# VectorE takes the products of token, turn, key/query and projection behind the next maximum

### What does this kernel compute?

```python
def reference(x, W_tok, b_tok, Wk, Wq, Wv, Wp, bp, w1, b1, w2, b2, wr, br):   # x: 8 x 750 x 256, all fp32
    h = einsum('btd,od->bto', concat([x[:, o:o + 744] for o in (0, 3, 6)], -1), W_tok) + b_tok   # 8 x 744 x 256
    n = layernorm(h)
    k, q, v = heads(n @ Wk.T), heads(n @ Wq.T), heads(n @ Wv.T)                # 16 heads of 16
    att = softmax(where(causal, q @ k.T / 4, -inf))
    h = h + merge(att @ v) @ Wp.T + bp
    n = layernorm(h)
    logits = n @ wr + br                                                       # 4 experts, the top 2 are taken
    gates, idx = softmax(top2(logits)), top2_index(logits)
    y = gelu(n @ w1[e] + b1[e]) @ w2[e] + b2[e]                                # for every expert e, 256 -> 1024 -> 256
    c = gelu(b1[e]) @ w2[e] + b2[e]
    return h + sum_k gates[k] * (y[idx[k]] - c[idx[k]] + sum_e c[e])
```

### Which lines change?

In the eight batches, VectorE alone walks the list in another order. An event of token, turn, key/query or projection is held until the next maximum event has been emitted and stands right behind it. All other events of VectorE, and the order of every other engine, stay as they are.

```diff
+def behind_max(events):
+    held = []
+    for e in events:
+        if e[0] in ("tok", "turn", "qk", "proj"):
+            held.append(e)
+            continue
+        yield e
+        if e[0] == "mx":
+            yield from held
+            held = []
+    yield from held
...
-def over_batches(eng, emit):
+def over_batches(eng, emit, order=iter):
     emit(front_events(), 0, 0)
     for b in range(NB):
-        emit(bank_in_turn(body_events(b == 0, b == NB - 1)), b, b + 1)
+        emit(order(bank_in_turn(body_events(b == 0, b == NB - 1))), b, b + 1)
...
-            over_batches(dve, emit)
+            over_batches(dve, emit, behind_max)
```

### Where does the old version spend its time?

One profiled execution on the slowest core, in us unless ns is written; L12 is line 12 of the kernel. 1 busy time (PEld: TensorE's weight loads), 2 busy tenths in 40 slices (PEclk: granted clock), 3 DMA queues, 4 the chain that ended last, 5 costly groups with the idle time before them and its releaser, 6 DMA issues.

```text
span 1679.3 us, 33288 instructions
## 1 busy us (share of the span) xinstructions
PE 1505.8 (90%) x10648; PEld 1177.2 (70%) x10648; DVE 1060.4 (63%) x3397; ACT 747.0 (44%) x1560; POOL 831.7 (50%) x928
## 2 busy tenths in 40 slices
PE   6698998997998988989988878899999999999997
PEld 5475575564664754755745426889999999999997
DVE  2466777686677687677776732755565555555553
ACT  1126645554565455456455541433333333333332
POOL 5315436646446457457364351355645444444444
PEclk9679999998998999999999878999999999999999
DMA  3613636636536456457266872555564554564560
GB/s 112 159 50 111 146 105 167 158 102 167 135 112 166 126 145 161 125 150 165 80 171 163 243 214 93 172 167 188 190 211 169 175 199 168 171 211 155 168 207 30
DMA packets 167548, 256.24 MB, mean 153 GB/s; under 512 B 31060, under 2 KB 98574, under 8 KB 167376
## 3 DMA queue, kind: packets, MB, share of 16 engines
q1 hardware_dynamic: 108816, 166.66, 34.4%
q10 hardware_dynamic: 34944, 50.34, 10.0%
q0 software_dynamic: 23616, 37.12, 7.8%
HBM read 173.92 MB, written 75.29 MB: 148 GB/s over the span
## 4 chain that ended last, share of the span: by engine, by line
PE 61%; issue 12%; DVE 12%; DMA 5%; ACT 4%; SPq 3%; POOL 3%; ACTq 0%; DVEq 0%; POOLq 0%
PE yb L1540 14%; PE l1b L1524 14%; PE pab L1360 9%; PE pvb L1472 7%; PE mxb L1428 6%; PE stb L1447 5%; DVE unused L1065 4%; DMA qst<-negp 2%; PE pab L1408 1%; SPq L599 1%; PE rb L1489 1%; ACT parts L941 1%; ACT hf L974 1%; POOL xs L708 1%; ACT prob L867 1%
## 5 line engine op out<-in xcount | busy, mean ns | idle before, releaser
L867 ACT ACTIVATE prob<-stb 124x496 f32<-124x496 f32 (+2 forms) x832 | 398.9, 505 | 368.9 <-PE stb L1447 351.0
L1065 DVE CUSTOM_DVE_ANT_0 unused<-mxb,mask_row 124x372 bf16<-124x372 f32 (+4 forms) x768 | 350.9, 484 | 79.4 <-PE mxb L1428 76.5
L1428 PE MATMUL mxb<-kst,qst 96*124 96x372 bf16 (+4 forms) x1024 | 312.2, 337 | 80.2 <-DVE mxp L1065 56.7
L1540 PE MATMUL yb<-w2p,hp 128*128 x2448 | 333.7, 281 | 12.1 <-DVE yo L1315 12.1
L1524 PE MATMUL l1b<-x2T,w1s 128*128 128x384 f32 x1632 | 338.8, 343 | 1.2 <-DVE x2T L1269 1.2
L1447 PE MATMUL stb<-qst,kst 99*124 99x372 bf16 (+4 forms) x1024 | 306.9, 333 | 32.8 <-ACT prob L867 18.5
L1540 PEld LDWEIGHTS yb<-w2p,hp 128*128 128x128 f32 x2448 | 319.3, 189 | 22.7 <-issue 22.6
L974 ACT ACTIVATE hf<-l1b,b1c 128x384 f32<-128x384 f32 x272 | 158.1, 581 | 344.6 <-PE l1b L1524 337.8
L1524 PEld LDWEIGHTS l1b<-x2T,w1s 128*128 128x128 f32 x1632 | 276.6, 190 | 1.5 <-DVE x2T L1269 1.4
L1428 PEld LDWEIGHTS mxb<-kst,qst 96*124 96x124 bf16 x1024 | 136.8, 142 | 168.0 <-DVE mxp L1065 105.2
L1301 DVE CAST hp<-hf 128x384 fp32r<-128x384 f32 x272 | 106.2, 391 | 230.5 <-ACT hf L974 225.1
(11 more groups left out here) (182 smaller groups left out, 1492.7 us busy)
## 6 DMA issues: line engine op xcount, KB each, us to landing
w1s<-ws SPq DMA_DIRECT2D x34, 2048.0 KB, 8.8
qk_s<-parts SPq DMA_DIRECT2D x64, 279.0 KB, 3.6
xg<-xs SPq DMA_DIRECT2D x34, 396.0 KB, 8.2
kst<-qk_s SPq DMA_DIRECT2D x32, 279.0 KB, 3.8
qst<-qk_s SPq DMA_DIRECT2D x32, 279.0 KB, 5.3
wraw<-in_w_all ACTq DMA_DIRECT2D x32, 256.0 KB, 4.1
ws<-whi ACTq DMA_DIRECT2D x32, 256.0 KB
ws<-wlo ACTq DMA_DIRECT2D x32, 256.0 KB
```

Source lines behind the costliest of these rows:

```text
L867: act.activation(dst, src, ACT.Exp, scale=DH ** -0.5).then_inc(exp_done, 1)
L1065: done = dve.tensor_tensor_reduce(out=unused[:, n % 2, e * w:(e + 1) * w], in0=src, in1=mask_row[:, T - w:T], scale=1.0, scalar=-3.0e38, o ...
L1428: done = nc.tensor.matmul(out, qst[g % NG][0:ROWS, h + e, TT * i:TT * i + TT], kst[g % NG][0:ROWS, h + e, k0:k0 + w], start=True, stop=True)
L1540: done = nc.tensor.matmul(yb[i][:, 0:D], hp[x][:, n % HPB, 128 * i:128 * i + 128], w2p[w][:, bass.ds(owners[t], 1), m, :], start=(m == 0 a ...
```

### How long did it take before?

| | before |
|---|---|
| median of 3 runs | 1684.94 us (1684.1 to 1689.43) |
| the profiled execution's own time | 1681.01 us |
| its span in the trace | 1679.3 us |
| TensorE matmuls busy | 1505.8 us (90%) |
| VectorE busy | 1060.4 us (63%) |
| ScalarE busy | 747.0 us (44%) |
| GpSimd busy | 831.7 us (50%) |
| mean granted TensorE clock | 0.948 of full speed |

### What was predicted before the run?

TensorE was taken to set the pace in the attention part, waiting 47.8 us for VectorE to empty maximum banks. A gain of 19 us minus 6 us given back made net 13 us less: 1672 us, between 1655 and 1688 us.

### Did it help?

Slower: a run takes 1.2% more time than it did.

The changed kernel is slower. It took 1706.16 us (median of 4 runs, 1705.61 to 1712.78) against 1686.47 us beside it (median of 4 runs); the ratio is 1.0116, with a 95% interval of 1.0092 to 1.014. The profiled execution has a span of 1711.1 us, 31.8 us more than that of before. The two profiled executions lie far apart by chance: that of before took 1681.01 us, 5.5 us less than its median, that of after 1712.78 us, 6.6 us more than its own.

The account below looks back on a forecast made before the run.

Parts of the forecast that it names:

- That TensorE waits less for the maxima: Attention part: maxima move ahead of products into VectorE's idle time, cutting TensorE's 47.8 us of waits in 72 waits.
- the share of a third: Part of TensorE's 47.8 us wait for maxima counted as saved: 16 us, scaled to seven batches 19 us.
- That this wait is worth its length in time: TensorE sets the pace in the attention part, so its shorter wait for maxima counted in full as 19 us gained.
- That held banks cost nothing: Products hold their bank longer, but two banks alternate and successive products stand mostly two or three steps apart: nothing counted.
- That the later statistics would hold up ScalarE: A maximum ahead of the last token addition delays the statistics by 0.9 us in each of seven batches: 6 us.
- The way to the other side: VectorE stands before uncomputed maxima; banks, split parts, normalisation held up, 0.3 us for some 150 products: about 1700 us; slower, 0.16.

### Why was the prediction wrong?

The prediction was 1672 us, in a range of 1655 to 1688 us, and faster with a chance of 0.66. The kernel took 1706.16 us, 19.7 us more than before, outside the range and to the other side.

**That TensorE waits less for the maxima** held. Over the whole span that wait fell from 56.7 to 38.6 us, 18.1 us, where 19 us had been expected. That the two numbers are so close is luck, since the share of a third that the sum took was a guess. VectorE's idle time ahead of key/query subtractions went from 39.4 to 1.0 us, between 250 and 1150 us.

**That this wait is worth its length in time**, the 19 us of gain in the sum, failed. TensorE did get through the steps of the key/query products sooner: by 0.6 us at two places of a batch and 0.85 us at a third, 6.8 us net over eight batches between steps 36 and 75, after other losses there. But the batch's next gate is not TensorE. At step 78, the score product that opens a batch's last group of heads, it needs the negated maxima. Three small transfers bring them, and the sum had no term for these. They came later, so that being early there was only waiting longer.

**The main cause of the loss is at that gate: the transfers land later.** In the traces, of which the changed one is 31.8 us longer, the steps 76 to 87 make 20.8 us of that. VectorE takes key/query products 6 and 7 behind a maximum, the first of them 0.9 us later, measured from the reduction of the row maxima in the same batch; GpSimd, which splits what VectorE has subtracted and then issues the next two row scatters, is late by as much. The transfers are issued only 0.4 us later. So the scatters come 0.40 us behind the first of the transfers instead of 0.20 us ahead, and the product that waits for the transfers starts 6.28 us after their first issue instead of 5.09 us. One batch of the old kernel had its scatters 0.35 us behind by itself, and there the product started 6.24 us after the issue. With only these two products of each batch behind the maximum the kernel took 1702.72 us against 1689.09 us (ratio 1.0078), and 17.4 of its trace's 23.1 us lie in those steps. With the changed order and the two scatters moved away, the transfers landed after 3.6 us in seven of eight batches, TensorE's wait at this product was gone but for 0.48 us in one batch, and the steps lost 1.8 us. The whole kernel was no faster for it (1711.13 us against 1688.39 us), since the moved scatters held up GpSimd's masks, which cost 26.4 us in steps 88 to 103. Putting a large store behind the transfers instead of ahead of them didn't help (1704.03 us against 1689.09 us, the product 7.25 us after the first issue), so the store isn't the obstacle.

Taking the two products out of the hold doesn't undo the loss either: with all the others behind the maximum the kernel took 1704.1 us against 1689.09 us. The scatters were then 0.04 us behind the first transfer and the product started at 5.82 us, halfway between. With all key/query products taken back, the steps 76 to 87 lost 2.0 us.

The last part to land is the one that counts. The Trainium skill, "DMA: Bandwidth & Descriptors", section "Queues, rings and completion order", says that an engine takes turns between its queues packet by packet, and that the increment of a semaphore lands only after every earlier write from that engine, across its queues. The trace agrees: for the same 5.8 KB a transfer, the last data packet ended 3.18 us after the first issue with no scatter of the other queue near, 4.24 us with the scatters in their old place and 5.46 us in the new one, and the last increment came at 3.61, 5.05 and 6.23 us.

**TensorE's clock made the wait dearer, and the prediction had no term for it.** Matmuls were busy for 26.1 us more with the same instructions, at a mean granted clock of 0.927 instead of 0.948. Not all of that is the clock: in steps 0 to 35 they were busy for 6.7 us more with less time at 1.2 GHz (11.4 instead of 14.5 us). About half of the 20.8 us comes at steps 76 and 77, up to the waiting product, and the rest right behind it, where TensorE runs at 1.2 GHz: the clock fell within 4 us in which TensorE was busy for 1.79 us, and the next 4 us had a clock of 0.50. Over the eight batches, steps 76 to 87 had 53.9 us at 1.2 GHz instead of 18.0 us, and only 7.4 us of their 20.8 us are idle time. The Trainium skill, "TensorE: Matmul & The Clock Gate", section "Part 1: The HAM clock gate", says that half rate is the resting state and that work of TensorE releases it; the trace agrees, with the fall at the wait and 1.00 again from 796 us on.

**That held banks cost nothing** failed; it was a term put at 0 us, because two banks alternate and the products stand two or three steps apart. Banks do alternate, but the transposition of the maxima takes one as well, so that at step 19 a token product follows whose bank waits on VectorE: 0.51 us of wait and a batch that is 0.75 us later, seven times in eight; and 0.66 us at step 33 in six batches, behind a projection product. With token, turn and projection products alone behind the maximum the kernel took 1700.26 us against 1689.09 us (ratio 1.0059), and 13.5 of the 19.7 us of its trace lie in steps 0 to 35. Taking one token and one projection product back out of the hold, on top of the moved scatters, gave 1700.23 us instead of 1711.13 us, and the delay at step 19 was gone.

**That the later statistics would hold up ScalarE** was right in kind. TensorE waited 3.6 us in seven places for the normalised rows, which it hadn't before, and the batch is 0.28 us later at step 27 in six batches, 1.7 us in all, where 6 us had been counted.

**The way to the other side** that the prediction named, banks and split parts held up by subtractions behind maxima that aren't there yet, with 1700 us, comes close to the measured time, in part by luck. It was given too small a chance, and its accounting was wrong: 0.3 us for each of 150 products is 45 us, which gives some 1730 us and not 1700, and the loss isn't spread over the products but lies at a few fixed points in each batch. The largest of them, the late landing of the transfers, isn't in it.

What stays open is the price of each part in time. The losses don't add: key/query products 6 and 7 alone behind the maximum cost 13.6 us, all the others without them 15.0 us, the whole 19.7 us. Without the opening wait, by putting two scatters at the batch's end, the changed order took 1705.34 us and the old one 1702.71 us. That the difference is 2.6 us there and 19.7 us here speaks for the landing as the larger part, but both of these kernels are slower than the one before through the scatters' new place, and the intervals leave room for 10 us. How a scatter 0.6 us later turns into a landing 1.2 us later is open. So is what else acts there: in the first batch, which has no scatters, the last increment came 3.61 us after the issue before and 4.53 us after, though the data packets ended at 3.2 us in both.

### What carries over to other kernels?

An engine that leads the busy time is only worth relieving as far as the next gate that it doesn't set. Before the order of a helper engine is changed, list what stands behind it in each step (the split of its result, the next engine's queue, the DMA issued from there) and find the transfers that something waits for; a shift of half a microsecond can put bulk DMA beside a small transfer. When two banks alternate, count every user of them in order, small ones too: the place where two follow each other at once sets the price. Align two traces by step before reading totals: here the time in which TensorE ran no matmul grew by 5.7 us only (179.2 instead of 173.5 us of the span), and the steps showed where 20.8 of 31.8 us were lost.

### What did the runs show of the hardware?

The landing of three 5.8 KB transfers, issued over 2.40 us, was 3.6 us after the first issue with no row scatter near, and the product waiting for them started at 5.09, 5.82 and 6.23 to 6.28 us with the first of two scatters at -0.20, 0.04 and 0.40 us from that issue. With it at 0.67 us, and a 279 KB store behind the transfers besides, the product started at 7.25 us. The last data packet of the transfers ended at 3.18 us with no scatter near, and at 4.24, 4.53 and 5.46 us with the first scatter at -0.20, 0.04 and 0.40 us.

The VectorE subtraction on 24 x 124 elements that ends the negated maxima ahead of step 78 took 0.28 us in seven of eight batches before, and 0.99 us in five of eight after. In the timeline of the kernel after it runs beside a GpSimd subtraction and ends at 781.63 us, 0.13 us behind it:

```profile
780.61 0.89 POOL L751 TENSOR_TENSOR parts<-rest,parts 128x372 bf16<-128x372 f32 x1
780.64 0.99 DVE L1103 TENSOR_TENSOR negp<-negr,negp 24x124 bf16<-24x124 f32 x1
...
781.46 0.67 POOL L734 TENSOR_SCALAR_AFFINE_SELECT prob<-prob 124x496 f32<-124x496 f32 x1
```

Before, in the same batch, that GpSimd subtraction had begun at 760.79 us and ended ahead of VectorE's at 762.36 us. It adds 0.7 us to the chain of the negated maxima, though the issue of their transfers moved by 0.4 us only, since the store ahead of them was late as well. No run isolates it.
